# Cross-attention scores in four 64x64 quadrants of TensorE, with a mask row block per head, a shared second score bank and a new order of steps

## Chip, cores and metric

One Trainium2 chip, eight cores. Each core runs the same program on its own eight of the 64 batches, with no exchange between cores. The metric is the device time in microseconds (us) of the slowest core.

## What is computed

A Perceiver layer over `x` (64 batches, 64 rows, 256 columns): cross-attention to `ctx_1024` (256 rows per batch), self-attention with two null keys per head, and a feed-forward with routed low-rank parts. The change touches only the cross-attention, and in it the scores:

```python
q = (dst @ Wq.T).reshape(B, T_q, H, D_K)      # H = 16 heads, D_K = 16
k = (src @ Wk.T).reshape(B, T_k, H, D_K)
scores = jnp.einsum('bqhd,bkhd->bhqk', q, k)
scores = jnp.where(mask, scores + bias[None], -1000000000.0)
attn = jax.nn.softmax(scores, axis=-1)
out = jnp.einsum('bhqk,bkhd->bqhd', attn, v).reshape(B, T_q, H * D_K)
x = x + _L0_xattn_ref(ctx_1024, _layernorm(x), mask, ...)
x = x + _L0_attn_ref(_layernorm(x), ...)
x = x + _L0_ffn_ref(_layernorm(x), ...)
```

## The kernel before

**Units.** A core works through four units (0 to 3) of two batches each. A step name ends in its unit and a number inside the unit: `x_scores.2.5` is step 5 of unit 2. Names beginning with `x_`, `a_` and `f_` belong to cross-attention, self-attention and feed-forward. The three stages of neighbouring units overlap: while unit 2 does its cross-attention, unit 1 does its self-attention, and so on. The last unit has nothing behind it, so the program ends in a tail of self-attention and feed-forward alone.

**Order.** There is one hand-listed order of steps for each engine (`ORDER`, five tables), and each engine runs its table strictly in a row. Semaphores tie the engines together. A step that waits holds up everything behind it on its engine. All DMAs are issued from SP's table.

**Scores.** q and k are split into a 16-bit high part and a low part. Before, a tile is one pair of heads of one batch: 128 query rows (two heads of 64) by 256 keys. One matmul (L756) makes it from a stationary `qst` (128 rows by 128 columns, block-diagonal in the two heads) and a moving `kst` (128 rows by 256). Of the 128 rows, 96 are high, low and high parts (MASK_ROW = 96), and 32 hold the mask: the constant KEEP in `qst`, and the mask times KEEP (`negm`) in `kst`. A step `x_scores.u.m` makes two tiles, one in each half of the bank `ps_s`. There are 8 steps for a unit.

**Behind the scores.** `x_bias` (VectorE, L1395) adds the position bias, writes `S` and takes the row extreme. `x_exp` (ScalarE, L1142) makes the exponentials. `x_turn_probs` (TensorE, L772) turns the two tiles in four transposes into the bank `ps_t`. `x_copy_probs` (ScalarE, L1158) copies `ps_t` to `pT`. `x_pv` (L792) multiplies with v. Before, `x_scores.m` waits until VectorE has read the last two tiles out of `ps_s`, and `x_turn_probs.m` until ScalarE has read `ps_t`. The two banks have nothing to do with each other.

**How the rows get into place.** In unit 0, TensorE picks the rows of q and k by matmuls with parts of an identity matrix (`x_sel_q`, `x_sel_k`, L701, 12 steps), and ScalarE and VectorE copy the results (`x_copy_sel`). In units 1 to 3, SP writes q and k to memory and reads them back in the new row order (`stack_q_out` L507, `stack_k_out` L497, `stack_q_in` L487, `stack_k_in` L515), and sets the mask rows from `negm` (`stack_mask` L481). The reads wait until the scores of the unit before have let go of `qst` and `kst`.

**Other names used below.** `x_k`, `x_v`, `x_q` (L656, L668, L694) are the projections, `x_out` (L822) ends cross-attention, `a_k` (L854) is the first large matmul of self-attention and needs the weights `a_wk` (SP step `piece.5`, L536). `f_final` (L1612) writes the output of a unit, `f_stats` and `f_norm` (L1328, L1334) open the feed-forward of a unit, `f_turn` (L981) is its first TensorE step.

Of the kernel before, what the change touches and what calls it, by code (L numbers as in the profile page):

```python
# [9 lines left out]
ALU = mybir.AluOpType  # L10
# [32 lines left out]
MASK_ROW = 96  # L43
# [30 lines left out]
    x_scores.1.0 x_scores.1.1 x_out.0 x_turn_probs.1.0 x_scores.1.2 x_turn_probs.1.1 null_gather x_scores.1.3
    x_pv.1.0 a_turn.0.0 x_turn_probs.1.2 x_scores.1.4 a_turn.0.1 a_k.0.0 x_scores.1.5 x_turn_probs.1.3 a_k.0.1
    x_turn_probs.1.4 a_q.0.0 a_q.0.1 x_scores.1.6 a_v.0.0 a_v.0.1 x_k.2.0 x_scores.1.7 x_turn.2 x_turn_probs.1.5
    a_turn_kq.0.0.0 x_q.2 x_pv.1.1 x_turn_probs.1.6 a_turn_kq.0.0.1 x_pv.1.2 x_turn_probs.1.7 x_turn_inv.1
    x_k.2.1 x_pv.1.3 x_spread_inv.1 a_turn_kq.0.1.0 x_v.2.0 x_out.1 a_turn_kq.0.1.1 x_scores.2.0 x_v.2.1
    a_scores.0.0 x_scores.2.1 x_turn_probs.2.0 a_turn.1.0 a_scores.0.1 a_turn.1.1 a_k.1.0 x_scores.2.2 a_k.1.1
    a_q.1.0 x_turn_probs.2.1 x_scores.2.3 a_q.1.1 a_turn_probs.0.0 x_turn_probs.2.2 a_v.1.0 x_scores.2.4  # L80
    x_pv.2.0 a_v.1.1 x_scores.2.5 a_turn_probs.0.1 x_turn_probs.2.3 a_turn_nulls.0 x_k.3.0 x_turn.3 x_scores.2.6
    a_pv.0.0 a_pv.0.1 x_q.3 x_turn_probs.2.4 a_out.0 x_scores.2.7 x_turn_probs.2.5 x_v.3.0 x_k.3.1 f_turn.0
    a_turn_kq.1.0.0 a_turn_kq.1.0.1 x_pv.2.1 x_turn_probs.2.6 a_turn_kq.1.1.0 a_turn_kq.1.1.1 x_turn_probs.2.7
# [155 lines left out]
def build(nc, io, out):  # L239
    with ExitStack() as ctx:  # L240
# [1564 lines left out]
```

## Time and profile before

| | |
|---|---|
| Median of the 2 runs shown | 246.53 us (233.71 and 259.36) |
| The profiled execution, its own time | 233.77 us |
| Its span, slowest of 8 cores | 232.0 us (cores 225.4 to 232.0) |
| TensorE (PE) busy | 215.1 us, 93% |
| VectorE (DVE) busy | 143.5 us, 62% |
| ScalarE (ACT) busy | 130.9 us, 56% |
| GpSimd (POOL) busy | 68.9 us, 30% |
| DMA moved | 21.02 MB, most of it in the first 100 us |

The profile shows one execution on its slowest core. A line of a timeline gives the start, the busy time, the engine, the line of the kernel and the operation, in brackets the idle time before it and what ended it. A busy time on PE holds the latency of the pipeline, so what a step costs PE is read from its start to the start of the step behind it. A tile shape such as 64*64 names the part of the array that a matmul uses. PEclk is the clock that was granted, in tenths of full speed.

### The profile page before, as it was taken

The page shows a single profiled execution, that of the slowest core. Times are in us where ns is not written, and L with a number is a line of the kernel's source. Part 1 is how long each engine was busy: PE and PEld are TensorE (multiplying, and loading weights), DVE is VectorE, ACT ScalarE, POOL GpSimd, SP SyncE. Part 2 cuts the span into 40 slices and gives each one's busy share as a digit, 9 for nine tenths or more (in the row PEclk, how much of TensorE's full clock was granted, in tenths as well). Part 3 has the DMA queues.
Part 4 walks back from the last instruction along what each step waited for, and adds up shares of the span by engine and source line. Part 5 has one row for each costly group of instructions (what it writes and reads, how often), then busy time and mean ns, then how long its engine had stood idle before and what let it go on. Part 6 is the DMA issues. An engine that isn't in the chain of part 4 may idle for free.

```text
span 232.0 us, 5251 instructions; the slowest of 8 cores (225.4 to 232.0 us)
## 1 busy us (share of the span) xinstructions
PE 215.1 (93%) x2031; PEld 147.2 (63%) x2031; DVE 143.5 (62%) x426; ACT 130.9 (56%) x343; POOL 68.9 (30%) x93
## 2 busy tenths in 40 slices
PE   6979989759999989999999999999999997799995
PEld 2545656534447664559788856885865774588774
DVE  2167562650267679957589986675696457945550
ACT  2157887682688558998286778263756403630120
POOL 8001560020879521392100205540116540010000
PEclk9999999995889999999999999999999999999999
DMA  5999639999412774011640000000000000000000
GB/s 135 164 273 351 195 97 233 215 244 347 164 26 72 206 239 147 3 25 60 169 108 30 3 0 4 3 24 0 3 3 0 3 23 0 4 3 0 25 0 23
DMA packets 13401, 21.02 MB, mean 91 GB/s; under 512 B 1216, under 2 KB 9024, under 8 KB 13376
## 3 DMA queue, kind: packets, MB, share of 16 engines
q1 hardware_dynamic: 13376, 20.68, 31.8%
q8 instruction: 16, 0.26, 0.5%
q14 instruction: 9, 0.07, 0.1%
HBM read 16.74 MB, written 2.88 MB: 85 GB/s over the span
## 4 chain that ended last, share of the span: by engine, by line
PE 67%; DMA 11%; DVE 8%; SPq 7%; ACT 4%; issue 2%; POOL 1%; DVEq 0%; ACTq 0%
PE ps_p L854 6%; PE ps_a L968 6%; PE ps_p L867 5%; DMA a_wk<-in_a_wkv 5%; PE ps_t L772 5%; PE ps_f L1057 4%; PE ps_p L883 4%; DMA kst<-negm 3%; PE ps_p L668 3%; PE ps_p L656 3%; PE ps_s L756 3%; PE ps_f L592 3%; PE ps_f L594 2%; PE ps_f L593 2%; DMA qst<-q_hbm 2%
## 5 line engine op out<-in xcount | busy, mean ns | idle before, releaser
L1142 ACT ACTIVATE S<-S,x_nmx 128x256 f32<-128x256 f32 x64 | 32.2, 505 | 8.9 <-DVE x_nmx L1395 8.5
L1395 DVE CUSTOM_DVE_ANT_0 S<-ps_s,bias 128x256 f32<-128x256 f32 x64 | 25.4, 419 | 11.4 <-PE ps_s L756 5.9
L1717 POOL TENSOR_TENSOR a_len<-a_len,half 128x8 f32<-128x8 f32 x16 | 27.4, 1713 | 1.3
L1158 ACT ACTIVATE pT<-ps_t 128x512 f32<-128x512 f32 x32 | 19.0, 593 | 7.1 <-PE ps_t L772 6.9
L772 PE MATMUL ps_t<-ident,S 128*128 128x128 f32 x128 | 20.2, 281 | 1.2 <-ACT pT L1158 0.9
L772 PEld LDWEIGHTS ps_t<-ident,S 128*128 128x128 f32 x128 | 14.8, 143 | 5.7 <-issue 3.1
L854 PE MATMUL ps_p<-a_wk,aT 128*128 128x512 f32 x28 | 15.5, 690 | 2.6 <-DMA a_wk<-in_a_wkv 2.6
L1457 DVE TENSOR_REDUCE a_len<-a_work 128x8 f32<-128x512 f32 x16 | 10.7, 676 | 9.6 <-ACT a_work L1201 9.5
L1689 POOL TENSOR_SCALAR a_rs<-a_mv 128x1 f32<-128x1 f32 x8 | 1.8, 223 | 49.2 <-DVE a_mv L1330 49.2
L756 PE MATMUL ps_s<-kst,qst 128*128 128x256 f16 x64 | 12.6, 279 | 3.7 <-DMA kst<-negm 1.4
L668 PE MATMUL ps_p<-wv,ctxT 128*128 128x256 f32 x64 | 15.5, 385 | 0.0
L968 PE MATMUL ps_a<-a_wo,aoT 128*128 128x256 f32 x64 | 14.5, 380 | 0.0
L656 PE MATMUL ps_p<-ctxT,wk 128*128 128x512 f32 x28 | 13.5, 599 | 0.4 <-DVE qT L1375 0.4
L883 PE MATMUL ps_p<-a_wv,aT 128*128 128x512 f32 x28 | 13.8, 623 | 0.0
L867 PE MATMUL ps_p<-a_wq,a_nT 128*128 128x512 f32 x28 | 13.4, 608 | 0.0
L756 PEld LDWEIGHTS ps_s<-kst,qst 128*128 128x128 f16 x64 | 5.6, 100 | 12.1 <-issue 8.1
L1199 ACT ACTIVATE a_raw<-ps_p 128x512 f32<-128x512 f32 x14 | 8.3, 594 | 8.5 <-PE ps_p L854 7.2
L968 PEld LDWEIGHTS ps_a<-a_wo,aoT 128*128 128x128 f32 x64 | 11.9, 191 | 1.4
L668 PEld LDWEIGHTS ps_p<-wv,ctxT 128*128 128x128 f32 x64 | 11.5, 190 | 2.0 <-issue 0.7
L1723 POOL TENSOR_TENSOR aN<-aS,a_sum 128x128 f32<-128x128 f32 x4 | 3.8, 938 | 29.0 <-DVE a_sum L1502 29.0
L1142 ACT ACTIVATION_READ_ACCUMULATOR S<-S,x_nmx 128x1 f32 x64 | 12.3, 192 | 0.0
L1464 DVE TENSOR_TENSOR a_raw<-a_raw,a_len 128x512 f32<-128x512 f32 x16 | 10.8, 682 | 1.5 <-POOL a_len L1717 1.4
(297 smaller groups left out, 526.2 us busy)
## 6 DMA issues: line engine op xcount, KB each, us to landing
ctxT<-in_ctxT SPq DMA_DIRECT2D x3, 512.0 KB, 7.8
k_hbm<-kT SPq DMA_DIRECT2D x6, 256.0 KB, 2.5
kst<-k_hbm SPq DMA_DIRECT2D x6, 256.0 KB, 3.8
bias<-in_bias SPq DMA_DIRECT2D x4, 256.0 KB, 8.0
kst<-negm SPq DMA_DIRECT2D x8, 128.0 KB, 3.2
stage<-in_f_wiT SPq DMA_DIRECT2D x1, 1024.0 KB, 10.6
a_wo<-in_a_wo SPq DMA_DIRECT2D x1, 1024.0 KB, 14.1
a_wk<-in_a_wkv SPq DMA_DIRECT2D x1, 1024.0 KB, 12.3
```

What stands on the lines that cost most here:

```text
L656: last = mm(ps_p[1 - g][:], wk[:, c, g * P:(g + 1) * P], ctxT[:, u % 2, c, :], start=(c == 0), stop=(c == KD - 1))
L668: last = mm(ps_p[1 - n][:, j * D:(j + 1) * D], ctxT[:, u % 2, c, t * P:(t + 1) * P], wv[:, c, :], start=(c == 0), stop=(c == KD - 1))
L756: last = mm(ps_s[:, t % 2 * TK:(t % 2 + 1) * TK], qst[:, pair, b, :], kst[:, pair, b, :], start=True, stop=True)
L772: last = turn(ps_t[:, (t % 2 * 2 + c) * P:(t % 2 * 2 + c + 1) * P], S[:, t % S_BUFS, c * P:(c + 1) * P], ident[:])
L854: last = mm(ps_proj(u, "k", n)[:], aT[:, c, :], a_wk[:, c, n * 512:(n + 1) * 512], start=(c == 0), stop=(c == KD - 1))
L867: last = mm(ps_proj(u, "q", n)[:], a_nT[:, c, :], a_wq[:, c, n * 512:(n + 1) * 512], start=(c == 0), stop=(c == KD - 1))
L883: last = mm(ps_proj(u, "v", n)[:], aT[:, c, :], a_wv[:, c, n * 512:(n + 1) * 512], start=(c == 0), stop=(c == KD - 1))
L968: mm(ps_a[1][:, 0:D], aoT[:, c, :], a_wo[:, c, :], start=(c == 0), stop=False)
L1142: go(S[:, t % S_BUFS, :], S[:, t % S_BUFS, :], ACT.Exp, bias=x_nmx[:, t:t + 1], scale=-1.0, accum_out=x_sum[:, t:t + 1]).then_inc(sem["exp ...
L1158: go(pT[:, first:first + 2].rearrange("p t c m -> p (t c m)"), ps_t[:], ACT.Copy)\
L1395: nc.vector.tensor_tensor_reduce(out=S[:, t % S_BUFS, :], in0=ps_s[:, t % 2 * TK:(t % 2 + 1) * TK], in1=bias[:, pair, :], scale=-1.0, scal ...
L1717: tt(ln, ln, half[:, 0:8], ALU.pow).then_inc(sem["a_len"], 1)
```

## The change

Two heads no longer share a block-diagonal stationary tile. A head has 64 rows of its own, 48 for its three parts and 16 for the mask (PART = 16). A step `x_scores.u.m` makes the same two tiles from four matmuls with 64 rows and 64 columns each, one in each quadrant of the array, with 256 moving columns each. `qst` is half as wide, since the zeros are gone. The heads in rows 0 to 63 write to `ps_t`, the bank into which the probabilities are turned, those in rows 64 to 127 to `ps_s`. So `x_scores` now also waits until ScalarE has copied every turned pair that stands in front of it, and `x_turn_probs` until VectorE has read the even tile of the last scores.

In unit 0 TensorE also places the mask rows, by matmuls over 32 rows with a small matrix `pick_mask`, so `stack_mask.0` is gone. `x_sel_q` has 2 steps of 32 matmuls where it had 4 of 6. `x_sel_k` has 8 steps of 6 matmuls where it had 8 of 3. There are 10 copies where there were 12. In units 1 to 3 every stacking DMA is split in two for the two row halves. `x_spread_q` (ScalarE and VectorE) is one operation over 128 partitions where it was two over 64. All five tables are new. The core of the diff, without the tables:

```diff
-MASK_ROW = 96
+PART = 16
-        qT, kT = split("qT", [P, KD, BU, 2, TQ]), sb("kT", [P, KD, 2, BU, TK], F16)
+        pick_heads = sb("pick_heads", [P, 2, QUAD, 4 * PART], F16)
+        pick_mask = sb("pick_mask", [2 * PART, 2 * PART], F16)
+        qT, kT = split("qT", [P, KD, BU, TQ]), sb("kT", [P, KD, 2, BU, TK], F16)
-        qst = sb("qst", [P, XPAIRS, BU, 2 * TQ], F16)
+        qst = sb("qst", [P, XPAIRS, BU, TQ], F16)
...
             def stack_k_in(u, g):
                 half_free(u, g)
-                for to, first in ((kst[0:32], 0), (kst[32:96], 0)):
-                    sp.dma_start(to[:, QUAD * g:QUAD * (g + 1)] ...
+                for r in range(2):
+                    for first, count in ((0, PART), (PART, 2 * PART)):
+                        sp.dma_start(kst[64 * r + first:64 * r + first + count, QUAD * g:QUAD * (g + 1)] ...
...
+            def select(m, r, half, f, first, of, to, start, stop):
+                quarter = 64 * r + 2 * PART * half
+                return mm(ps_sel(m)[quarter:quarter + 2 * PART, to], pick_heads[:, r, f, first:first + 2 * PART], of,
+                          start=start, stop=stop)
+
+            def select_rows(m, r, of, to):
+                quarter = 64 * r + 2 * PART
+                return mm(ps_sel(m)[quarter:quarter + 2 * PART, to], pick_mask[:], of, start=False, stop=True)
...
             def x_sel_q(g):
+                for f in range(QUAD):
+                    to = slice(f * BU * TQ, (f + 1) * BU * TQ)
+                    hi, lo = (qT[:, k, g].rearrange("p b q -> p (b q)") for k in range(2))
+                    for r in range(2):
+                        for half in range(2):
+                            select(m, r, half, f, 2 * PART, hi, to, True, False)
+                    for r in range(2):
+                        select(m, r, 0, f, 0, lo, to, False, True)
+                        last = select_rows(m, r, keep[:, to], to)
...
             def x_sel_k(slot):
+                for r in range(2):
+                    select(m, r, 0, f, PART, hi, every, True, True)
+                    select(m, r, 1, f, 2 * PART, lo, every, True, False)
+                for r in range(2):
+                    last = select_rows(m, r, negm[:], every)
...
             def x_scores(u, m):
-                for t in (2 * m, 2 * m + 1):
-                    b, pair = t // XPAIRS, t % XPAIRS
-                    last = mm(ps_s[:, t % 2 * TK:(t % 2 + 1) * TK], qst[:, pair, b, :], kst[:, pair, b, :],
-                              start=True, stop=True)
+                turned = in_front(f"x_scores.{u}.{m}", "x_turn_probs")
+                if turned:
+                    pe.wait_ge(sem["probs_copied"], turned)
+                b, n = m // 4, m % 4
+                for parity in range(2):
+                    for r in range(2):
+                        rows = slice(64 * r, 64 * r + 64)
+                        last = mm((ps_t, ps_s)[r][64 * parity:64 * parity + 64, 0:TK], qst[rows, 2 * n + parity, b, :],
+                                  kst[rows, 2 * n + parity, b, :], start=True, stop=True)
...
             def x_turn_probs(u, m):
+                pe.wait_ge(sem["biased"], 2 * in_front(f"x_turn_probs.{u}.{m}", "x_scores") - 1)
```

Three places in the tables matter below. The first is the start of TensorE's table, from the q projection of unit 0 to the first scores. Before (L694 q projection, L668 v projection, L701 picks of q and k, L756 scores):

```order
L694 MATMUL ps_f<-xnT,wq 128x128 x4
L668 MATMUL ps_p<-wv,ctxT 128x256 x4
L701 MATMUL ps_o<-qT,id 32x256 x6
L701 MATMUL ps_t<-kT,id 32x512 x3
L701 MATMUL ps_a<-kT,id 32x512 x3
L701 MATMUL ps_a<-qT,id 32x256 x6
L701 MATMUL ps_o<-kT,id 32x512 x3
L701 MATMUL ps_t<-kT,id 32x512 x3
L756 MATMUL ps_s<-kst,qst 128x256 x2
```

Now, the last quarter of the first q pick and what follows up to the first two matmuls of the scores (L715 picks over 128 rows, L721 picks over 32 rows, L676 v projection, L783 scores):

```order
L715 MATMUL ps_o<-qT,pick_heads 32x128 x5
L721 MATMUL ps_o<-x,pick_mask 32x128
L715 MATMUL ps_o<-qT,pick_heads 32x128
L721 MATMUL ps_o<-x,pick_mask 32x128
L715 MATMUL ps_f<-kT,pick_heads 32x512 x4
L721 MATMUL ps_f<-negm,pick_mask 32x512 x2
L715 MATMUL ps_a<-kT,pick_heads 32x512 x4
L721 MATMUL ps_a<-negm,pick_mask 32x512 x2
L715 MATMUL ps_a<-kT,pick_heads 32x512 x4
L721 MATMUL ps_a<-negm,pick_mask 32x512 x2
L676 MATMUL ps_p<-wv,ctxT 128x256 x4
L783 MATMUL ps_t<-kst,qst 64x256
```

Picks over 128 rows and over 32 rows alternate, four such rows stand three more times above the first one shown, and the v projection has moved from the front of the picks to behind four of them.

The second place is SP's table around the stacking of unit 1. Before, from the reads of q on:

```order
L487 DMA qst<-q_hbm 64x2x1024
L487 DMA qst<-q_hbm 32x2x1024
L481 DMA kst<-negm 32x4x512
L536 DMA wo<-in_woT 128x512
L515 DMA kst<-k_hbm 32x2048
L515 DMA kst<-k_hbm 64x2048
L481 DMA kst<-negm 32x4x512
L536 DMA a_wk<-in_a_wkv 128x2x1024
L536 DMA a_wq<-in_a_wq 128x2x1024
L536 DMA a_wv<-in_a_wkv 128x2x1024
```

Now, from the weights `a_wo` on:

```order
L544 DMA a_wo<-in_a_wo 128x8x256
L568 DMA f_n<-in_null_vT 128x256
L544 DMA a_wk<-in_a_wkv 128x2x1024
L547 DMA stage<-in_f_wiT 128x2x1024
L544 DMA wo<-in_woT 128x512
L511 DMA q_hbm<-qT 64x2x128 x4
L560 DMA pack<-in_pack 128x1536
L500 DMA k_hbm<-kT 64x2x512 x2
L489 DMA kst<-negm 16x4x512 x2
L530 DMA qst<-q_hbm 32x2x512
L530 DMA qst<-q_hbm 16x2x512
```

`a_wk` has moved from behind the stacking of unit 1 to ahead of it; `a_wq` and `a_wv` stay behind it, after the next load of `x`.

The third place is VectorE's table at the entry of the tail, where unit 1 ends (f_out), unit 2 enters its feed-forward (f_st, f_mv, f_n) and unit 3 is in self-attention (a_raw, akT). Before:

```order
L1529 SCALAR_TENSOR_TENSOR x<-ps_a,x 128x256
L1464 TENSOR_TENSOR a_raw<-a_raw,a_len 128x512 x2
L1612 SCALAR_TENSOR_TENSOR f_out<-ps_f,g,x 128x256
L1328 BN_STATS f_st<-x 128x6
L1330 BN_AGGR f_mv<-f_st 128x2
L1464 TENSOR_TENSOR a_raw<-a_raw,a_len 128x512
L1334 TENSOR_SCALAR f_n<-x,f_mv,f_rs 128x256
L1471 COPY akT<-ps_a 128x8x64
```

Now:

```order
L1549 SCALAR_TENSOR_TENSOR x<-ps_a,x 128x256
L1346 BN_STATS f_st<-x 128x6
L1348 BN_AGGR f_mv<-f_st 128x2
L1484 TENSOR_TENSOR a_raw<-a_raw,a_len 128x512 x2
L1352 TENSOR_SCALAR f_n<-x,f_mv,f_rs 128x256
L1632 SCALAR_TENSOR_TENSOR f_out<-ps_f,g,x 128x256
L1491 COPY akT<-ps_a 128x8x64
```

The statistics and the norm of unit 2 have moved ahead of the output of unit 1.

## Rows read from the trace of the kernel before

**Rows 1.** The page: span, and the granted clock in 40 slices.

```profile
span 232.0 us, 5251 instructions; the slowest of 8 cores (225.4 to 232.0 us)
...
PEclk9999999995889999999999999999999999999999
```

**Rows 2.** Waits of PE over the run: us in total, times, longest.

```profile
PE ps_p L854 <- DMA a_wk<-in_a_wkv: 2.6, 1, 2.6
...
PE ps_s L756 <- DMA qst<-q_hbm: 1.0, 1, 1.0
```

**Rows 3.** Busy by stretch: us, PE, PEld, DVE, ACT, POOL, PEclk, DMA share, GB/s.

```profile
53.00:70.00 17.00, 17.00 (x40) 7.70 (x40) 6.41 (x18) 10.07 (x25) 9.24 (x10) 0.78 0.49 163
```

**Rows 4.** PE in order of time, unit 0, first picks and first scores.

```profile
11.65 1.96 PE L668 MATMUL ps_p<-wv,ctxT 128*128 128x256 f32 x8
13.63 0.41 PE L701 MATMUL ps_o<-qT,id 128*32 128x256 f16 x6
13.87 0.39 PE L701 MATMUL ps_t<-kT,id 128*32 128x512 f16 x3
...
16.89 0.38 PE L756 MATMUL ps_s<-kst,qst 128*128 128x256 f16 x2 [1.43 <-DMA kst<-negm]
```

**Rows 5.** PE in order of time: one 32*64 matmul between whole-array ones.

```profile
32.28 0.38 PE L756 MATMUL ps_s<-kst,qst 128*128 128x256 f16 x2
32.59 0.21 PE L616 MATMUL ps_a<-ident,pack 32*64 32x32 f32 x1
32.73 0.66 PE L772 MATMUL ps_t<-ident,S 128*128 128x128 f32 x4
```

**Rows 6.** PE in order of time: self-attention scores in 64*64 quadrants.

```profile
122.33 0.38 PE L756 MATMUL ps_s<-kst,qst 128*128 128x256 f16 x2
122.64 0.70 PE L919 MATMUL ps_a<-akT,aqT 64*64 64x66 f32 x32
123.27 0.44 PE L999 MATMUL ps_f<-ident,zr 128*128 128x128 f32 x2
```

**Rows 7.** All engines in order of time, unit 0, around the last scores.

```profile
33.46 0.58 ACT L1158 ACTIVATE pT<-ps_t 128x512 f32<-128x512 f32 x1
...
34.19 0.63 PE L772 MATMUL ps_t<-ident,S 128*128 128x128 f32 x4 [0.23 <-ACT pT L1158]
...
34.65 0.38 PE L756 MATMUL ps_s<-kst,qst 128*128 128x256 f16 x2
...
34.85 0.60 ACT L1158 ACTIVATE pT<-ps_t 128x512 f32<-128x512 f32 x1
34.87 0.81 PE L668 MATMUL ps_p<-wv,ctxT 128*128 128x256 f32 x3
35.07 0.42 DVE L1395 CUSTOM_DVE_ANT_0 S<-ps_s,bias 128x256 f32<-128x256 f32 x1 [0.55 <-PE ps_s L756]
```

**Rows 8.** PE in order of time, start of unit 1.

```profile
43.69 0.39 PE L756 MATMUL ps_s<-kst,qst 128*128 128x256 f16 x2 [0.87 <-DVE x_nmx L1395]
...
46.30 0.63 PE L772 MATMUL ps_t<-ident,S 128*128 128x128 f32 x4 [0.70 <-ACT pT L1158]
```

**Rows 9.** SP's DMA issues in order of time, stacking of unit 2.

```profile
73.55 1.21 SPq L507 DMA_DIRECT2D q_hbm<-qT  x2
...
75.53 1.14 SPq L515 DMA_DIRECT2D kst<-k_hbm  x2
76.77 1.26 SPq L487 DMA_DIRECT2D qst<-q_hbm  x2
```

**Rows 10.** Chain of work that ended last: start, us, what.

```profile
40.29 12.27 DMA a_wk<-in_a_wkv
...
77.44 5.05 DMA qst<-q_hbm
```

**Rows 11.** DVE in order of time, entry of the tail.

```profile
189.16 0.48 DVE L1612 SCALAR_TENSOR_TENSOR f_out<-ps_f,g,x 128x256 f32<-128x256 f32 x1 [1.83 <-PE ps_f L1057]
...
191.55 0.41 DVE L1334 TENSOR_SCALAR f_n<-x,f_mv,f_rs 128x256 f32<-128x256 f32 x1 [0.78 <-POOL f_rs L1691]
```

More of the change, by code:

```diff
@@ L74 @@
[L74 to L83, printed above, removed]
@@ new lines @@
+    a_turn_kq.2.0.0 x_spread_inv.3 x_pv.3.3 a_turn_kq.2.0.1 a_v.2.1 x_out.3 a_turn_kq.2.1.0 f_y.0
+    a_turn_kq.2.1.1 a_turn.3.0 f_turn.1 a_turn.3.1 a_scores.2.0 f_z.1 a_k.3.0 a_k.3.1 f_turn_z.1 a_scores.2.1
+    a_v.3.0 f_base.1.0 f_lora.1.0 a_q.3.0 a_turn_probs.2.0 f_second.1.0 a_q.3.1 a_turn_nulls.2 a_turn_probs.2.1
+    f_base.1.1 a_pv.2.0 f_lora.1.1 a_pv.2.1 f_second.1.1 a_out.2 f_y.1 a_turn_kq.3.0.0 a_turn_kq.3.1.0 f_turn.2
+    a_turn_kq.3.0.1 a_turn_kq.3.1.1 f_z.2 a_v.3.1 a_scores.3.0 f_turn_z.2 a_scores.3.1 f_base.2.0 f_lora.2.0
@@ L696, in x_q @@
                 last.then_inc(sem["q_done"], 1)
-            def stacked(first, pair):
-                rows = id16[:].rearrange("p (r f) -> p f r", f=4)[:, pair % 4, :]
-                return lambda quarter, to, of: mm(
-                    ps_sel(first)[32 * quarter:32 * quarter + 32, to], rows, of, start=True, stop=True)
             def x_sel_wait(m):
@@ L714, in x_sel_q @@
+            def x_sel_q(g):
+                m = 5 * g
+                if g == 0:
                     pe.wait_ge(sem["id16_ready"], 1)
                     pe.wait_ge(sem["q_spread"], 1)
+                    pe.wait_ge(sem["half"], 4)
                 x_sel_wait(m)
-                for j in range(2):
-                    pair = 2 * n + j
-                    select = stacked(m, pair)
-                    for quarter, k in ((0, 0), (1, 1), (2, 0)):
-                        last = select(quarter, slice(j * 4 * TQ, (j + 1) * 4 * TQ),
-                                      qT[:, k, pair // 4].rearrange("p b h q -> p (b h q)"))
@@ L1339, in make_id16 @@
                 dve.wait_ge(sem["ident_loaded"], 16)
-                nc.vector.tensor_copy(id16[:], ident[:]).then_inc(sem["id16_ready"], 1)
+                dve.wait_ge(sem["half"], 3)
+                for r in range(2):
+                    last = nc.vector.tensor_copy(
+                        pick_heads[:, r].rearrange("p f (i d) -> p f i d", d=PART)[:, :, 1:3],
+                        ident[:, 64 * r:64 * r + 64].rearrange("p (d f) -> p f d", f=QUAD).unsqueeze(2)
+                        .broadcast_to([P, QUAD, 2, PART]))
+                last.then_inc(sem["id16_ready"], 1)
             def make_sum():
```

362 lines of the change are left out of this document (180 added, 182 removed).

## Prediction, made before the changed kernel ran

> **What bounds the kernel now.** Read the page first. The span of the slowest core is 232.0 us and the execution took 233.77 us, so 1.8 us lie around the span [rows 1]. The median of the two runs shown, 246.53, is the middle of 233.71 and 259.36; the sum below is made against 233.77, which lies at the lower of the two.
>
> TensorE (PE) is busy for 93% of the span, and its waits are few. The longest is 2.6 us for the weights `a_wk`; the scores wait 1.0 us for `qst` once [rows 2]. The granted clock is full (2.4 GHz) but for a stretch in the second quarter [rows 1]. There, from 53 to 70 us, directly behind the wait for `a_wk`, its mean is 0.78, so part of the stretch ran at 1.2 GHz [rows 3]. So from the first scores at 16.89 to about 189 us [rows 4, 11] the kernel is bound by what stands in TensorE's table. The reader should look for what each change adds to that table in time, from start to start, and for new waits in it. The start and the tail, where one unit is alone, are bound by chains across engines.
>
> **What a tile shape costs.** The two score matmuls of a step take 0.22 us when a whole-array matmul follows (34.65 to 34.87) [rows 7]. When one in part of the array follows, 0.31 us pass (32.28 to 32.59, 122.33 to 122.64) [rows 5, 6]. Entering another shape costs 0.09 us. The lone 32*64 matmul has 32 columns, and the next starts 0.14 us later [rows 5]; 32 columns take at most 0.03 us (a transpose of 128 takes about 0.115 us, 34.19 to 34.65 for four [rows 7]), so leaving costs 0.11. I take 0.10 for each change of shape.
>
> The Trainium skill, page "TensorEngine Tiling (Array Packing)", section Tiling Modes, says that a change of the tiling mode drains TensorE; the 0.09 and 0.11 us agree. The same page's overview gives up to twofold for each dimension of at most 64; by that alone the score term below would be -3.5 us, not +3.2, and I go by the rows.
>
> **The change part by part.**
>
> *Scores.* The 64*64 rows of self-attention show that quadrants do run side by side: 32 entries of 66 columns would take 1.9 us in a row at the transposes' rate and took 0.63 [rows 6]. A step now has four matmuls of 256 columns: 0.11 us if all four run at once (half of 0.22), plus 0.10 to enter and 0.10 to leave, 0.31 to 0.32. That is 0.10 more than 0.22, and for 32 steps +3.2 us. Bounds: -3.5 us with changes of shape at nothing, +5.1 if the leaving takes the 0.15 us that rows 6 leave over and entering 0.12.
>
> *Picks in unit 0.* Before, 12 steps of 0.24 us [rows 4] take 2.9 us. Now a k pick has four matmuls of 512 columns side by side (0.22), a change, two over 32 rows (0.22), a change: 0.64 us, eight times 5.1. A q pick does this in four quarters of 128 columns (0.055 us each): five of them one behind the other and four changes, 0.675 us, so 2.7 for a step and 5.4 for two. In all 10.5, or +7.6 us. Of this 1.4 us take the place of the wait for the mask DMA, which is gone [rows 4], and I let 1.0 us fall into moments in which TensorE waits for ScalarE, such as the 0.23 us of rows 7. The v projection (1.98 us at most [rows 4]) now lies behind four picks instead of in the wait ahead of them, and the halved split of q lets the picks start earlier; I set the two against each other. Sum +5.2 us; bounds +0.4 (changes at nothing: 5.7 - 2.9 - 2.4) and +7.6.
>
> *One bank for two things.* Before, the scores waited only for VectorE and the transposes only for ScalarE. Now they form one ring: scores to bias 0.42 us (34.65 to 35.07), bias 0.42, transposes to copy 0.66 (34.19 to 34.85), copy to the next TensorE step 0.73 (33.46 to 34.19) [rows 7]. With one more handover this is 2.3 us for a step. In unit 0 the seven steps from first to last scores took 2.54 us each (16.89 to 34.65 [rows 4, 7]), so the ring nearly fits; I add 0.6. In units 1 to 3 the large projections hide it where the table puts one between scores and transposes. Where only a short step stands there (0.2 to 0.6 us, about a third of 24 steps) TensorE waits 0.2 to 0.7 us, 2.6 us in all, and copies that queue behind an exponential on ScalarE add 1.0. Two waits of the old loops, 0.87 and 0.70 us [rows 8], go. Net +2.6; bounds -1.0 (all hidden) and +7.4 (0.35 us in each of 24 steps).
>
> *Stacking DMAs.* The same rows take twice the issues on SP: two writes of q took 1.21 us, two reads of k 1.14, two reads of q 1.26 [rows 9]; now there are four of each. In unit 2 the reads of q wait behind the second half of q's writes and the reads of k: 1.2 + 2.3 + 2.5 = 6.0 us of issuing, where it was 0.6 + 1.14 + 1.26 = 3.0 and a mask of 0.6. The last read took 5.05 us to land [rows 10]; half the bytes may save 1 us. From q's low part to the last row landed that is 6.0 + 4 = 10 us where it was 3.0 + 0.6 + 5.05 = 8.7, so the wait of 1.0 [rows 2] grows by about 1.2. In unit 1 the reads of k queue behind four reads of q that wait for the last scores of unit 0, 0.7; the second half of k is late by about 0.7 in unit 2 and 0.4 in unit 3. Sum +3.0; bounds 0 and +5.
>
> *Weights earlier.* `a_wk` was issued behind the whole stacking of unit 1 and landed 12.27 us later [rows 10]. It is now issued ahead of it and should be there well before its use. The wait of 2.6 us goes, and with it the low clock: 17 us at 0.78 are 17 x 0.22 = 3.7 us [rows 3]. Sum -6.3; bounds -6.3 and 0.
>
> *Tail.* f_stats and f_norm of unit 2 stood behind the output of unit 1, so the norm ended at 191.96 us where the output ended at 189.64 [rows 11]. Now they run while f_y (TensorE) still works, and f_turn.2 only waits for the output: -2.3 us.
>
> *At nothing:* fewer mask DMAs and memsets at the start and single copies in x_spread_q lie beside other work.
>
> Sum: 3.2 + 5.2 + 2.6 + 3.0 - 6.3 - 2.3 = +5.4 us; the span 237.4, the time 239.2 us.
>
> **Rivals.**
>
> *Faster: shapes change for nothing.* If the cost in rows 5 belongs to those pairs and not to quadrants and picks, the scores give -3.5 and the picks +0.4: 239.2 - 6.7 - 4.8 = 227.7 us. It decides below about 0.03 us for a change. For it speaks only that no row shows a 128*32 beside a 32*32 matmul; against it, two shapes show the same 0.09. This is also what the page's overview would give. Chance 0.16.
>
> *No change: ring and stacking hide.* If the new table places every wait under work, these two terms are -1.0 and 0: 239.2 - 3.6 - 3.0 = 232.6 us. For it: the 24 steps of units 1 to 3 lie between 43.69 [rows 8] and the output at 189.16 [rows 11], about 6 us for each. Chance 0.24.
>
> *Slower still: the ring binds everywhere,* since ScalarE runs exponentials and copies in one row: +7.4 instead of +2.6, 244.0 us. Chance 0.10.
>
> *Slower still: the next weights come late.* `a_wq` now stands behind the stacking and the load of x that waits for x_out.0. If it takes `a_wk`'s 12.27 us [rows 10], it lands about when a_q.0 is due; later by 2 us, the clock falls again and most of the 6.3 is lost: 244 to 245 us. Chance 0.08.
>
> *The quadrants don't run at once:* 0.44 + 0.20 us for a step, +13 us. Rows 6 speak against it. Chance 0.02.
>
> **How the numbers follow.** My forecast, 239.2 us, has 0.40 with its own range of 235 to 242. Within 2% of 233.77 is 229.1 to 238.4, about what a measurement of this kernel can tell from no change. Faster: the first rival, 0.16, and little else: 0.17. Same: the second rival's 0.24 and 0.17 of the forecast's own range, 0.41. Slower: the rest of the forecast, 0.23, and the other three: 0.42 in all. The range of 229.0 to 245.5 leaves out about 0.11 below and 0.08 above.
>
> **What would show it.** In the profile after: the k pick should take about 0.64 us from start to start and the q pick 2.7; scores before a whole-array matmul 0.31 from the end of what stands ahead. The last scores of unit 0 should come near 40 us instead of 34.65, x_out.0 near 48. PE should wait for `pT` and for `x_nmx` in many short pieces, for `qst` some 2 us in unit 2, and not for `a_wk`; the clock should stay full at 50 to 70 us. f_norm of unit 2 should end before the output of unit 1. The forecast is wrong if the picks cost 0.3 us a step, or if PE's waits for `pT` are gone or over 8 us.

## The result, and the profile after

| | before | after |
|---|---|---|
| Median | 233.70 us (10 runs) | 249.70 us (11 runs) |
| Ratio after to before, 95% interval | | 1.0685 [1.0634, 1.0735] |
| Profiled execution, its span | 232.0 us | 248.3 us |
| Spans of its cores | 225.4 to 232.0 us | 235.6 to 248.3 us |

The change makes the kernel 6.9% slower. The forecast was 239.2 us with a range up to 245.5, so the direction was right and the size was missed. Some executions are disturbed, such as the 259.36 us among the first two of before (hence the median of 233.70 here instead of 246.53); medians are over all executions shown, ratios leave the disturbed ones out.

The page of the changed kernel, its span and the granted clock in 40 slices, where [rows 1] show the same of before:

```profile
span 248.3 us, 5564 instructions; the slowest of 8 cores (235.6 to 248.3 us)
...
PEclk9985779999998999799999999999999999999999
```

The clock is low in the fourth to sixth slice, which is unit 0, and again near 100 us. The stretch at 53 to 70 us [rows 3] is clean in this core. In cores 1, 2 and 6 it is not: behind waits of 2.3 to 2.6 us at the first scores of unit 1 the clock falls to the 1.2 GHz level for some 3.4 us (core 2: 0.50 from 61.9 to 65.3 us). The cores of the same execution differ (span, mean granted clock):

```profile
core 4: 235.6 us, clock 1.000
...
core 7: 248.3 us, clock 0.961
```

Core 4 never lost its clock and took 235.6 us, 1.8 us less than the span of 237.4 that was forecast. Core 7 lost it twice in unit 0 and once more near 100 us, ran at 0.81 from 76.4 to 82.7 us, and took 12.7 us more with the same program. Its mean clock of 0.961 stands for 9.7 us lost of its 248.3. In the other executions, too, the cores at a clock of 1.000 took 236.1 to 237.4 us.

TensorE (PE) of core 7 in order of time, the first picks:

```profile
14.31 0.28 PE L715 MATMUL ps_o<-qT,pick_heads 128*32 128x128 f16 x5 [0.43 <-DVE pick_heads L1360]
14.53 0.23 PE L721 MATMUL ps_o<-x,pick_mask 32*32 32x128 f16 x1
14.68 0.23 PE L715 MATMUL ps_o<-qT,pick_heads 128*32 128x128 f16 x1
14.84 0.22 PE L721 MATMUL ps_o<-x,pick_mask 32*32 32x128 f16 x1
15.00 0.29 PE L715 MATMUL ps_o<-qT,pick_heads 128*32 128x128 f16 x5
...
17.05 0.48 PE L715 MATMUL ps_f<-kT,pick_heads 128*32 128x512 f16 x4
17.46 0.61 PE L721 MATMUL ps_f<-negm,pick_mask 32*32 32x512 f16 x2
18.00 0.62 PE L715 MATMUL ps_a<-kT,pick_heads 128*32 128x512 f16 x4
...
19.07 0.62 PE L715 MATMUL ps_a<-kT,pick_heads 128*32 128x512 f16 x4
...
20.16 3.78 PE L676 MATMUL ps_p<-wv,ctxT 128*128 128x256 f32 x8
23.87 0.37 PE L783 MATMUL ps_t<-kst,qst 64*64 64x256 f16 x1
```

From 14.31 to 17.05 the q pick takes 2.74 us at full clock: four times the 0.68 us that were worked out (2.7). The k pick behind it takes 1.07 us (18.00 to 19.07) and the v projection 3.71, because the clock has fallen. Busy by stretch (us, PE, PEld, DVE, ACT, POOL, PEclk, DMA share, GB/s), core 7:

```profile
14.30:17.10 2.80, 2.79 (x36) 1.56 (x36) 0.48 (x2) 0.00 (x0) 0.80 (x2) 1.00 0.98 265
17.10:24.00 6.90, 6.90 (x31) 3.22 (x30) 1.98 (x3) 1.68 (x3) 0.00 (x0) 0.51 1.03 278
24.00:27.00 3.00, 3.00 (x39) 1.43 (x35) 1.05 (x5) 1.58 (x5) 0.00 (x0) 0.99 0.87 254
27.00:34.30 7.30, 7.30 (x36) 4.09 (x31) 2.39 (x7) 2.67 (x7) 0.00 (x0) 0.53 0.17 68
34.30:50.00 15.70, 14.55 (x119) 7.78 (x119) 6.46 (x29) 11.06 (x32) 3.15 (x6) 1.00 0.08 13
```

With each of the two runs of picks come about 7 us at 1.2 GHz, although PE stands busy throughout. The starts of five marks in the PE rows (the end of the span in the last column) show where the time went:

| | scores 0.0 | x_out.0 | x_out.1 | f_y.1 | end |
|---|---|---|---|---|---|
| before, slowest core | 16.89 | 43.92 | 80.27 | 185.51 | 232.0 |
| after, core 4 (full clock) | 19.21 | 48.72 | 82.03 | 192.19 | 235.6 |
| after, core 7 (slowest) | 23.87 | 56.51 | 91.21 | 204.93 | 248.3 |

By x_out.0 core 7 is 12.6 us behind before, core 4 is 4.8 us. The later stages differ in every core: from x_out.1 to f_y.1 the eight cores of before take 104.2 to 105.2 us, those of the changed kernel 110.2 to 113.7; from f_y.1 to the end it is 46.5 to 46.7 against 43.4. Three more places answer to terms of the prediction. First PE of core 7 around the last scores of unit 0 and at the first scores of units 1 and 2:

```profile
46.75 0.63 PE L796 MATMUL ps_t<-ident,S 128*128 128x128 f32 x4 [0.63 <-DVE x_nmx L1415]
47.22 1.88 PE L664 MATMUL ps_p<-ctxT,wk 128*128 128x512 f32 x4
49.03 0.29 PE L783 MATMUL ps_t<-kst,qst 64*64 64x256 f16 x1
49.03 0.29 PE L783 MATMUL ps_s<-kst,qst 64*64 64x256 f16 x1
49.03 0.29 PE L783 MATMUL ps_t<-kst,qst 64*64 64x256 f16 x1
49.04 0.29 PE L783 MATMUL ps_s<-kst,qst 64*64 64x256 f16 x1
49.26 0.92 PE L676 MATMUL ps_p<-wv,ctxT 128*128 128x256 f32 x3
```

```profile
59.21 0.27 PE L783 MATMUL ps_t<-kst,qst 64*64 64x256 f16 x1 [1.67 <-issue]
...
98.25 0.27 PE L783 MATMUL ps_t<-kst,qst 64*64 64x256 f16 x1 [3.03 <-issue]
...
99.92 3.28 PE L878 MATMUL ps_p<-a_wk,aT 128*128 128x512 f32 x4
```

The four quadrants start within 0.01 us, and the next matmul starts 0.23 us after them. Behind the wait of 3.03 us the first large projection takes 3.12 us (99.92 to 103.04), where at full clock four such matmuls take 1.8 (47.22 to 49.03): the clock is low there too. Then the waits of PE over the run (us in total, times, longest):

```profile
PE ps_t L783 <- issue: 5.9, 4, 3.0
...
PE ps_t L796 <- DVE x_nmx L1415: 0.8, 2, 0.6
...
PE ps_t L783 <- ACT pT L1176: 0.6, 2, 0.4
```

The long ones under `issue` are 1.67 us at the first scores of unit 1, 3.03 at those of unit 2 and 1.04 at the third scores of unit 3. A wait for `a_wk` [rows 2] is no longer among them, in any core. Last VectorE (DVE) at the entry of the tail, where [rows 11] had the norm 2.39 us behind the output:

```profile
207.88 0.41 DVE L1352 TENSOR_SCALAR f_n<-x,f_mv,f_rs 128x256 f32<-128x256 f32 x1 [0.47 <-POOL f_rs L1715]
208.59 0.48 DVE L1632 SCALAR_TENSOR_TENSOR f_out<-ps_f,g,x 128x256 f32<-128x256 f32 x1 [0.29 <-PE ps_f L1081]
```

### The profile page after: what moved, and what is told of

Read it like the earlier page. It is cut to its first block, busy times and chain, and to the rows that moved or that the text cites. A ratio compares the mean times of both kernels' runs of the same rounds, so it can differ in the third digit from the quotient of the medians.

```text
span 248.3 us, 5564 instructions; the slowest of 8 cores (235.6 to 248.3 us)
## 1 busy us (share of the span) xinstructions
PE 231.7 (93%) x2159; PEld 151.3 (61%) x2159; DVE 143.7 (58%) x422; ACT 128.5 (52%) x338; POOL 67.9 (27%) x96
## 4 chain that ended last, share of the span: by engine, by line
PE 79%; DVE 7%; issue 4%; DMA 3%; ACT 3%; SPq 2%; POOL 1%; DVEq 0%
PE ps_p L676 6%; PE ps_a L992 6%; PE ps_t L796 6%; PE ps_p L878 6%; PE ps_p L891 5%; PE ps_p L664 4%; PE ps_p L907 4%; PE ps_t L783 3%; PE ps_f L1081 3%; PE ps_f L600 3%; PE ps_o L816 3%; PE ps_f L602 2%; PE ps_f L601 2%; PE ps_a L980 2%; DMA kst<-k_hbm 2%
## 5 line engine op out<-in xcount | busy, mean ns | idle before, releaser
L1415 DVE CUSTOM_DVE_ANT_0 S<-ps_t,bias 128x256 f32<-128x256 f32 x32 | 13.5, 422 | 36.8 <-PE ps_s L783 36.1
L676 PE MATMUL ps_p<-wv,ctxT 128*128 128x256 f32 x64 | 19.2, 452 | 0.1
L783 PE MATMUL ps_t<-kst,qst 64*64 64x256 f16 x64 | 10.0, 300 | 6.6 <-issue 5.9
L783 PEld LDWEIGHTS ps_t<-kst,qst 64*64 64x64 f16 x64 | 3.9, 107 | 19.5 <-issue 17.7
L676 PEld LDWEIGHTS ps_p<-wv,ctxT 128*128 128x128 f32 x64 | 13.7, 226 | 3.3 <-issue 0.6
L878 PE MATMUL ps_p<-a_wk,aT 128*128 128x512 f32 x28 | 15.0, 660 | 0.0
L664 PE MATMUL ps_p<-ctxT,wk 128*128 128x512 f32 x28 | 14.2, 625 | 0.0
L907 PE MATMUL ps_p<-a_wv,aT 128*128 128x512 f32 x28 | 13.7, 613 | 0.0
L1415 DVE CUSTOM_DVE_ANT_0 S<-ps_s,bias 128x256 f32<-128x256 f32 x32 | 13.3, 416 | 0.1
L1741 POOL TENSOR_SCALAR a_len<-a_len 128x8 f32<-128x8 f32 x16 | 4.7, 292 | 29.4 <-DVE a_len L1477 29.0
L1484 DVE TENSOR_TENSOR a_raw<-a_raw,a_len 128x512 f32<-128x512 f32 x16 | 11.7, 739 | 1.2 <-POOL a_len L1743 1.2
```

What stands on the lines that cost most here:

```text
L664: last = mm(ps_p[1 - g][:], wk[:, c, g * P:(g + 1) * P], ctxT[:, u % 2, c, :], start=(c == 0), stop=(c == KD - 1))
L676: last = mm(ps_p[1 - n][:, j * D:(j + 1) * D], ctxT[:, u % 2, c, t * P:(t + 1) * P], wv[:, c, :], start=(c == 0), stop=(c == KD - 1))
L783: last = mm((ps_t, ps_s)[r][64 * parity:64 * parity + 64, 0:TK], qst[rows, 2 * n + parity, b, :], kst[rows, 2 * n + parity, b, :], start=T ...
L878: last = mm(ps_proj(u, "k", n)[:], aT[:, c, :], a_wk[:, c, n * 512:(n + 1) * 512], start=(c == 0), stop=(c == KD - 1))
L907: last = mm(ps_proj(u, "v", n)[:], aT[:, c, :], a_wv[:, c, n * 512:(n + 1) * 512], start=(c == 0), stop=(c == KD - 1))
L1415: nc.vector.tensor_tensor_reduce(out=S[:, t % S_BUFS, :], in0=(ps_t, ps_s)[t % 2][:, 0:TK], in1=bias[:, pair, :], scale=-1.0, scalar=BIG, ...
```

## Experiments

Ratios are to the kernel before, taken on the same chip. Stages are timed between the starts of the marks named.

**1. Picks of one shape, in the changed kernel.** The small matrix and its moving operands are filled up to 128 rows.

```diff
-negm = sb("negm", [32, BU * TK], F16)
+negm = sb("negm", [P, BU * TK], F16)        # rows 32 to 127 zero
-pick_mask = sb("pick_mask", [2 * PART, 2 * PART], F16)
+pick_mask = sb("pick_mask", [P, 2 * PART], F16)
-keep = x2[0:2 * PART, 0, :].bitcast(F16)
+keep = x2[:, 0, :].bitcast(F16)
```

> The changed kernel with the mask rows of unit 0 picked over all 128 rows (the stationary matrix and the two moving operands are filled up with zero rows or rows that meet zeros), so that every pick has the shape 128*32 and no change of shape stands between picks; same number of matmuls and columns. By columns at full clock a k pick takes 0.44 us instead of 0.65 and a q pick 0.44 instead of 2.74, so 6 us of TensorE's table go. Theory A (the changes of shape let the granted clock fall): the clock stays at 2.4 GHz from 17 to 35 us in all cores, the slowest span comes to 231 to 234 us, the time to about 234. Rival B (narrow tiles alone let it fall, whatever their shapes): the clock falls as before at 17 to 20 us and the time is about 244. Rival C (the fall has nothing to do with the picks but with the loads or with what comes ahead): also 244, with the same low stretch at the same time.

Measured: 239.70 us (236.88 to 242.83), ratio 1.0143 [1.0068, 1.0217] where the changed kernel has 1.0685, so by the ratios some 12.7 us less. PE of core 1, from the last quarter of the q pick to the third k pick, and the stretch with its granted clock (columns as above):

```profile
15.85 0.28 PE L715 MATMUL ps_o<-qT,pick_heads 128*32 128x128 f16 x5
...
15.96 0.39 PE L715 MATMUL ps_f<-kT,pick_heads 128*32 128x512 f16 x4
...
16.40 0.39 PE L715 MATMUL ps_a<-kT,pick_heads 128*32 128x512 f16 x4
```

```profile
15.50:25.00 9.50, 9.10 (x140) 5.87 (x142) 5.86 (x18) 6.20 (x16) 0.79 (x2) 1.00 1.01 258
```

The q pick began at 15.51 and takes 0.45 us instead of 2.74, a k pick 0.44 instead of 0.65, and from 14 to 40 us no core loses its clock. x_out.0 starts at 43.3 to 46.2 us in all eight cores. So it is the picks. Rival C falls. A and B are not told apart by this alone, since the picks are also shorter now. By the ratio the time is about 237 us, 3 us above what A gave. The wait at the first scores of unit 2 is still there, with a low clock behind it in five cores (between 84 and 95 us), but taking that wait away gained nothing that can be told (experiment 6), and the new order alone costs as much (experiment 5).

**2. Added matmuls, in the kernel before.** A step behind the first q pick writes into the score bank that is not yet in use.

```diff
+def added():
+    for f in range(4):
+        for n in range(2):
+            for quarter in range(4):
+                mm(ps_s[32 * quarter:32 * quarter + 32, to], stat, of[:, 0:P], ...)
+            for quarter in (1, 3):
+                mm(ps_s[32 * quarter:32 * quarter + 32, to], stat[0:32], of[0:32, 0:P], ...)
-x_v.0.0 x_sel_q.0 x_sel_k.0
+x_v.0.0 x_sel_q.0 added x_sel_k.0
```

The control takes all 128 rows in the second loop. `added_twice` has the step twice. `added_one_quarter` has instead 96 matmuls of 128*32 in one quarter of the array.

> The kernel before with 48 small matmuls added behind its first q pick, into the score bank that is not yet in use: four times twice four matmuls of 128*32 and two of 32*32, with 128 columns each, so 16 changes of shape; their results are overwritten and nothing else is changed. By the rows of the changed kernel they take 16 x (0.055 + 0.10) = 2.5 us, of which a part lies in the wait for the mask rows. Theory A (changes of shape let the clock fall): the granted clock falls to 1.2 GHz from about 16 us in most cores, and the time rises by 6 to 12 us. Rivals B and C: it does not fall more than with matmuls of one shape, and the time rises by 1 to 3 us.

> The same addition with all 48 matmuls in the shape 128*32, the control: about 0.8 us of TensorE's time, most of it inside the wait for the mask rows. Theory A: clock as before, time within 1 us of the kernel before. Rival B (narrow tiles alone): the clock falls here as much as with two shapes, and the time rises by 5 us or more. Rival C: nothing changes in either.

> The kernel before with the 48 added matmuls of two shapes taken twice, 5.3 us in one piece behind the first q pick, with 2 us of whole-array v projection directly ahead of them. E (amount): the clock falls to 1.2 GHz behind them in several cores, and the time rises by 8 us or more over the kernel before. D (what stands ahead): the clock stays, and the time rises by what the matmuls take, 2.7 us more than with one helping, so to 238 to 239.

> The kernel before with 96 added matmuls of 128*32 and 128 columns each, all in one quarter of the array's columns, so one behind the other and without a change of shape: 96 x 0.055 = 5.3 us, as long as the addition in added_twice (which is 32 changes of shape and made the clock fall in every core), at the same place, into the same bank not yet in use. If the pauses at the changes of shape let the clock fall, it stays full here and the time comes to 234 to 237 (added_twice: 237). If it is enough that a narrow part of the array works for 5 us, it falls in most cores between 16 and 26 us, as there, and the time is 236 to 239.

| | changes of shape | added | clock low at 16 to 26 us in | ratio |
|---|---|---|---|---|
| added_one_shape | 0 | 0.7 us | 0 of 8 cores | 1.0019 [0.9978, 1.0060] |
| added_two_shapes | 16 | 2.8 us | 0 of 8 | 1.0061 [1.0015, 1.0106] |
| added_twice | 32 | 5.7 us | 8 of 8 | 1.0199 [1.0139, 1.0260] |
| added_one_quarter | 0 | 5.2 us | 0 of 8 | 1.0157 [1.0087, 1.0228] |

The added time is read from the first q pick to the first k pick, less the 0.24 us of before; for added_twice it is that of core 0, whose clock fell only at the end of the piece. The stretch of core 2 with its granted clock, first added_twice, then added_one_quarter (columns as above), and PE of the latter (core 6):

```profile
16.00:26.00 10.00, 10.00 (x104) 5.10 (x105) 3.90 (x10) 3.15 (x8) 0.79 (x3) 0.66 0.98 324
```

```profile
16.00:26.00 10.00, 9.85 (x125) 7.31 (x122) 4.82 (x15) 4.21 (x12) 2.22 (x5) 1.00 0.99 315
...
16.52 5.41 PE L710 MATMUL ps_s<-qT,id 128*32 128x128 f16 x94
```

One helping of changes leaves the clock here as it is, so my first theory, that changes of shape as such let it fall, missed here (6 to 12 us expected). Two helpings in one piece let it fall in every core, to the 1.2 GHz level for 3 to 7 us. About the same length without changes does so in none. So the changes of shape let it fall; that a narrow part of the array works is not enough. That it is the pauses they bring is an inference: 32*32 matmuls without a change of shape were not run. In time the two are not told apart, as their intervals overlap, and the 8 us or more that went with theory E did not come (+2.0%, under 5 us).

The Trainium skill, page "TensorE: Matmul & The Clock Gate", section "A second HAM failure mode: psum-queue depth-cycling", tells of a kernel in which frequent short idle moments between groups of matmuls made the clock switch between its levels. added_twice agrees in so far as the clock fell (0.66 in core 2) where the work is cut by pauses of about 0.1 us; added_two_shapes, with half as many of them, shows no fall.

**3. The v projection, moved ahead of the picks or cut up between them, in the changed kernel.**

```diff
-x_k.0.1 x_sel_q.0 x_sel_k.0 x_sel_k.1 x_sel_k.2 x_v.0.0 x_scores.0.0
+x_k.0.1 x_v.0.0 x_sel_q.0 x_sel_k.0 x_sel_k.1 x_sel_k.2 x_scores.0.0                       (v_first)
+x_k.0.1 x_sel_q.0 x_v_half.0.0.0 x_sel_k.0 x_sel_k.1 x_v_half.0.0.1 x_sel_k.2 ...           (v_between)
```

> The changed kernel with one step moved in TensorE's table: the first v projection of unit 0 (eight whole-array matmuls, 1.7 us at full clock) stands again ahead of the picks, as in the kernel before, instead of behind four of them. Nothing is added or left out. Since 16 changes of shape added to the kernel before did not make the clock fall, two explanations are left. D (it is what stands ahead: an engine that comes out of short whole-array work and waits straight into narrow alternating picks loses its clock): the clock stays full in unit 0 and the time comes to 238 to 241. E (it is the amount of alternating narrow work, 2.7 + 0.65 x 3 us in one piece and as much again behind): the clock falls as before and the time stays at 248 to 251.

> The changed kernel with its picks as they are, changes of shape and all, and nothing added: only the two v projections of unit 0 are cut into halves of four whole-array matmuls (0.87 us each) and set between the picks (behind the first q pick, behind the second k pick, ahead of and behind the second q pick), so that no piece of alternating narrow work is longer than about 2.8 us; in the changed kernel the pieces are 4.7 to 6 us, in the run v_first 8.4 us. One piece of 2.7 us did not make the clock fall in the kernel before (added_two_shapes), one of 5.3 us did in every core (added_twice). If the length of the piece decides, the clock stays at 2.4 GHz until x_out.0, x_out.0 comes at 47 to 49 us instead of 49 to 57, and the time is 238 to 242 (what is left is the wait and the clock at the first scores of unit 2). If it is the whole amount of narrow work in unit 0, however it is cut, the clock falls as in the changed kernel and the time stays at 248 to 251.

v_first took 247.47 us, 1.0649 [1.0587, 1.0712]. Core 1, the stretch of the picks and the one behind (columns as above):

```profile
16.00:24.50 8.50, 8.46 (x97) 3.92 (x96) 2.94 (x8) 3.48 (x8) 0.32 (x1) 1.00 1.03 357
24.50:31.40 6.90, 6.90 (x33) 3.84 (x32) 2.39 (x7) 2.66 (x7) 0.00 (x0) 0.52 0.29 115
```

Whole-array work ahead of the picks does not prevent the fall: it comes in all eight cores, 3.3 to 8.9 us behind the first pick (8.7 in core 1; in six cores of the changed kernel 2.6 to 5.0), and lasts 6.8 to 13.7 us. D is out, E holds. For v_between the executions scatter too much for a ratio (median 253.55 us, 248.0 to 256.9). Its profiled one (248.0) shows that the cut helps in part. Behind the first picks the clock is low in 4 of 8 cores (6 in the changed kernel), between 26 and 34 us in 1 of 8 (5 in the changed kernel). In those four the fall begins 2.6 to 2.9 us behind the first pick, so about at the end of one q pick of 16 changes, as many as added_two_shapes has without a fall. Neither expectation was met; how many changes it takes, and what decides between the cores, is open.

**4. The two moves of the new order, in the kernel before.**

```diff
-piece.9 piece.7 load_pick stack_k_out.1.0 ... stack_mask.1.1 piece.5 piece.4
+piece.9 piece.7 piece.5 load_pick stack_k_out.1.0 ... stack_mask.1.1 piece.4
-a_unit.3.1.0 f_final.1 f_stats.2 a_unit.3.1.1 f_norm.2
+f_stats.2 a_unit.3.1.0 a_unit.3.1.1 f_norm.2 f_final.1
```

> The kernel before with only two of the moves of the new order: the weights a_wk loaded ahead of the stacking of unit 1, and statistics and norm of unit 2 ahead of the output of unit 1 on VectorE. The prediction gave -6.3 us to the first (2.6 us of waiting and 3.7 us of low clock) and -2.3 us to the second. If both sizes hold, about 225 us; if the low clock behind the wait has another cause, about 229; if the waits only move on, 232 or more.

Measured: 231.52 us, 0.9887 [0.9833, 0.9941], -2.0 us against the -8.6 of the two terms. From x_out.0 to x_out.1 the slowest core of before took 36.35 us; here six of eight cores take 30.7, so the wait and its low clock did go. But two cores of before already took 30.8 to 30.9 there, four others 32 to 34, and the slowest core of this run is another one, held up at its first scores. The tail's move gives its part in every core: from f_y.1 to the end they take 45.5 to 45.7 us, 1.0 less than before. So of the 2.0 us (2.6 by the ratio) 1.0 to 1.6 is left for the move of the weights: 5.6 us in one core were worth less than a third of that to the slowest of eight.

**5. The new order alone: all five new tables, with the tiles and the banks of before.**

> The kernel before (two heads in one whole-array tile, two independent banks, one DMA for both halves, mask rows by DMA) in the new order: all five tables of the changed kernel, with the steps that only the kernel before has (two mask DMAs and two q picks of unit 0, their two copies) put in at the places of their neighbours. It tells what the order alone is worth. By the prediction's terms (weights -6.3, tail -2.3) the slowest span would be about 224 us and the time 225 to 226. If instead the order gives little by itself, as its two moves alone did (-2.0 us), the time is 229 to 233. The difference to the changed kernel at full clock (spans of 236 us) is then what quadrants, ring and doubled DMAs cost: 12 us in the first case, about 7 in the second.

Measured: 236.83 us, 1.0168 [1.0095, 1.0241]. Both cases expected less. Three waits of PE (its slowest core) stand out against [rows 2]:

```profile
PE ps_s L755 <- DVE x_nmx L1394: 2.2, 2, 1.6
...
PE ps_a L700 <- ACT qst L1136: 1.4, 1, 1.4
PE ps_o L700 <- DVE id L1339: 1.1, 1, 1.1
```

All but 0.6 us of them lies in unit 0, and in six cores the clock is low there, without any alternating picks: waits can bring it down too. At full clock (core 0) unit 0 takes 28.7 us from the first scores to x_out.0, where before took 27.0. From x_out.0 to x_out.1 six cores take 33.5 us (30.7 in six of experiment 4), from x_out.1 to f_y.1 all take 107.2 to 107.6 (before 104.2 to 105.2), from there to the end 43.3 to 43.4 (before 46.5 to 46.7). So the order costs time in every unit and gains it in the tail. In fairness to the order, its unit 0 holds two picks and two copies that it was not made for. The other corner, the quadrants in the old order, was not tried: the old tables put two scores in a row where the shared bank wants transposes between them.

**6. The stacking, in the kernel of experiment 1.** On SP the reads of k of unit 2 go ahead of q's writes (k_reads_first). The q projection of unit 2 stands earlier (q_early). With that, the reads of k of unit 1 go ahead of those of q (both_early).

```diff
-stack_mask.2.1 stack_q_out.2 stack_k_in.2.0 stack_q_in.2
+stack_mask.2.1 stack_k_in.2.0 stack_q_out.2 stack_q_in.2            (k_reads_first)
-x_turn_probs.1.5 x_pv.1.1 x_turn.2 x_scores.1.7 x_v.2.0 x_turn_probs.1.6 x_q.2
+x_turn.2 x_turn_probs.1.5 x_pv.1.1 x_scores.1.7 x_q.2 x_v.2.0 x_turn_probs.1.6     (q_early)
-stack_q_in.1 stack_k_out.1.1 stack_k_in.1.0
+stack_k_in.1.0 stack_q_in.1 stack_k_out.1.1                         (both_early, on top of q_early)
```

> The changed kernel with picks of one shape (as in the run one_shape), and on SP the reads of k for unit 2 issued ahead of q's writes instead of behind them; the same DMAs. In one_shape the first scores of unit 2 waited 1.8 to 3.7 us, and the granted clock fell behind that wait in six of eight cores. If the order of the issues on SP makes this wait (the four writes of q take 2.6 us of issuing, the four reads of k 1.7, the four reads of q 2.7, one behind the other), the reads of k now fall into the time in which SP waits for q, the reads of q are issued 1.7 us earlier, the wait falls to 0 to 2 us, the clock stays in more cores, and the time falls from 239.7 to 236 to 237. If the wait is for the landing of the last read or for x_turn_probs, it stays, and so does the time.

> The changed kernel with picks of one shape (as in one_shape), and the transposes and the projection of q for unit 2 moved ahead of the v projection and of one pair of transposes (on TensorE; the copies on ScalarE and VectorE follow). The same work. In k_reads_first the reads of q waited 4.2 us for the writes of q to land, so the chain q projection, writes, landing, reads, landing sets the first scores of unit 2, not the order of the issues. If so, everything in it comes about 2.4 us earlier, the wait at these scores (1.2 to 4.0 us in one_shape and k_reads_first) falls to 0 to 1.5, the clock stays behind it, and the time comes to 235 to 237 instead of 239. If the wait stays, something else holds these scores.

> The run q_early with one more move, on SP: the first reads of k for unit 1 are issued ahead of the reads of q and of the second writes of k, instead of behind them. Same DMAs. The first scores of unit 1 waited 1.2 to 2.4 us in q_early for these reads (issued from 40.5 us, though what they need had been there since about 37). If the order of issues makes this wait, it falls to under 0.5 us and the time goes from 237.0 to 235 to 236; the two waits together then make the stacking term, some 4 us instead of the 3.0 predicted. If the last landing sets it, the wait and the time stay.

k_reads_first: 239.09 us, 1.0287 [1.0225, 1.0349], a miss. SP of its core 6, q's writes and reads:

```profile
77.34 2.58 SPq L511 DMA_DIRECT2D q_hbm<-qT  x4
84.09 1.73 SPq L530 DMA_DIRECT2D qst<-q_hbm  x4
```

The writes are issued by 79.92 and the reads only at 84.09: SP waits 4.2 us for the writes to land. The first scores of unit 2 still wait 2.2 to 4.0 us, and the ratio is above that of experiment 1 (1.0143). q_early starts that chain earlier: 236.99 us, 1.0204 [1.0148, 1.0261]. PE of its core 6 there:

```profile
81.16 0.60 PE L928 MATMUL ps_a<-ident,a_raw 128*128 128x128 f32 x4
81.69 0.29 PE L786 MATMUL ps_t<-kst,qst 64*64 64x256 f16 x1
```

The wait is gone (0.3 us at most, in core 5), and from 80 to 100 us this core's clock is 1.00, as no core loses it there. The time of 235 to 237 came, but it is not told from experiment 1, whose interval it overlaps. both_early: 239.57 us, 1.0287 [1.0248, 1.0326], a miss. The first scores of unit 1 still wait 0.4 to 2.1 us, now behind later reads of q, and in five cores the third scores, which need the second half of k, wait 0.4 to 2.3 us. The wait moved on.

**7. A version that beats both.** The kernel of experiment 4, with unit 0's mask DMAs ahead of the position bias and the q projection of unit 2 one step earlier.

> The kernel before with the two moves of before_moves (weights a_wk ahead of the stacking of unit 1; statistics and norm of unit 2 ahead of the output of unit 1), and two more moves: the two mask DMAs of unit 0 are issued ahead of the position bias, for which the first scores waited 1.4 us, and the transposes and projection of q for unit 2 stand one step earlier. Expected 229 to 231, against 231.5 for before_moves and 232 to 233.7 for the kernel before; if the waits only move to the next thing that is late, the same as before_moves.

Measured: 229.64 us, 0.9878 [0.9828, 0.9929]. It is no better than experiment 4 within the intervals, so the two further moves bring nothing that can be told, but both versions beat the kernel before by 1.1 to 1.2% and the changed kernel by 7 to 8%.

## Why the prediction was wrong, step by step

**Scores, +3.2: right.** 0.23 us from the scores to the next start, and 0.09 on entering: `L664` took 1.81 us (47.22 to 49.03), where four such matmuls take 1.72 in core 4 (from 28.85 on). The quadrants run side by side. The rival in which shapes change for nothing is out.

**Picks in unit 0, +5.2: the step that failed.** Its prices held at full clock: 0.65 us for a k pick, 2.74 for a q pick, x_out.0 at 48.72 in core 4 (48 forecast). What it left out is that this many changes of shape in a row lower the granted clock. It priced each change by its pause of 0.10 us and took 2.4 GHz for granted, so even its upper bound of +7.6 was too low: x_out.0 came 12.6 us late in the slowest core, 7.8 of it behind core 4, and 6.8 of that is the clock (6.90 us at 0.51 and 7.30 at 0.53). Experiments 1 and 2 show it from both sides. Over the whole run the clock took 9.7 us from core 7, whose span is 10.9 above the forecast: these 6.8, 1.7 behind the wait near 100 us, and 1.2 in the stretch at 0.81. "The clock should stay full" was asked only of 50 to 70 us, where it did in five of eight cores.

**One bank, +2.6: too much.** PE's waits for `pT` and `x_nmx` are 1.4 us in all, where the two of [rows 8] alone were 1.57. In no core are they over 1.6. The ring fits, so the term is near its lower bound of -1.0, and the rival in which it binds everywhere is out.

**Stacking DMAs, +3.0: the size about right, the place in part.** The wait at the first scores of unit 2 rose from 1.0 us [rows 2] to 3.03, the one at those of unit 1 is 1.67 and the one in unit 3 is 1.04, together +4.7 in core 7. In core 4 they are 1.79, 1.21 and, at the third scores of unit 2, 0.92, together +2.9. It gave unit 2 most and unit 1 only 0.7. In unit 2 the queue on SP does not set it; the round trip of q's writes and reads does (experiment 6). And behind 3.03 us of waiting the clock falls once more, which stood only in the rival on late weights (PE waits for `a_wq` in no core). That is one more route to the miss, worth 1.3 us at the projection shown.

**Weights, -6.3: a step that failed too, right at most in the core it was read from.** The wait for `a_wk` went. But it was core 6's (cores 1 and 4 waited 1.8 and 2.8 us, the other five not at all), and the others stood close behind, so the kernel gained 1.0 to 1.6 us (experiment 4). And the 0.78 of [rows 3] mixes two stretches, here in core 6 of before (columns as above):

```profile
51.90:58.70 6.80, 6.01 (x12) 3.21 (x13) 1.10 (x4) 2.20 (x6) 0.25 (x1) 0.50 0.98 338
...
62.40:67.10 4.70, 4.70 (x12) 2.12 (x11) 2.41 (x7) 3.73 (x10) 4.56 (x3) 0.81 0.05 19
```

The second is not the wait's: core 7 of before, which has no such wait, shows 0.81 from 62.2 to 66.9 us. It is 0.9 of the 3.7 us.

**Tail, -2.3: near, by luck.** From f_y.1 to the end it is 43.4 us in every core instead of 46.5, so -3.1. But the move that was priced gives 1.0 by itself (experiment 4), and the new order without the quadrants gives the whole 3.1 (experiment 5). Some 2 us come from other moves that had no term.

**The new order as a whole** had no term of its own besides these two gains. Alone it costs 1.7% (experiment 5), with its gains in it: at full clock some 2.8 us in the stage of unit 1 and 2.5 in those of units 2 and 3. So the agreement of core 4 with the forecast span is in part luck: the order was worse than the sum had it, the ring better.

## What to carry to other kernels

Price a change of tile shape twice: by its pause, and by the clock if many stand in a row, and then fill the smaller operand up with zero rows so that all have one shape, which costs no columns. A gain read from the slowest core is worth only what separates it from the next ones, so read the same stretch in all cores first. Where a wait ends with a chain of writing, landing, reading and landing, start the chain earlier: that took the wait away here, though no time that could be told, while another order of issues only moved it.

## What the runs showed of the hardware

A busy PE row is no sign of a full clock: in 17.10 to 24.00 us PE is busy for 6.90 of 6.90 us at a clock of 0.51. 32 changes of shape over 5.7 us lowered the clock in 8 of 8 cores, 96 matmuls of one shape in a quarter of the array over 5.2 us in none. The same program on eight cores keeps its clock in one core and loses 9.7 us by it in another (1.000 and 0.961), and which core it is changes from run to run.
